# Splitting the last group's projections by tile in a four-layer graph network kernel

## The chip, the cores and the metric

The kernel runs on all 8 cores of one Trainium2 chip. The batch of 128 graphs is divided over the cores, 16 graphs each, and the cores do not talk to each other. The metric is the device time in microseconds of the slowest core, from one launch; the profile shows the slowest core of one execution.

## The reference

Four residual layers over `x` of 128 graphs with 64 nodes and 384 features. Each begins with a layer norm and a relu.

```python
h = relu(layernorm(x)); x = x + L0(h, adj)   # two sublayers of masked graph attention
h = relu(layernorm(x)); x = x + L1(h, adj)   # 12-head attention with an adjacency bias
h = relu(layernorm(x)); x = x + L2(h, adj)   # two sublayers of directed graph convolution
h = relu(layernorm(x)); x = x + L3(h, adj)   # 12-head attention, then an output matrix
# L3:
q, k, v = x @ Wq.T, x @ Wk.T, x @ Wv.T + bv  # 12 heads of 32 features
a = softmax(q k^T * SCALE + adj)             # rows with all scores 0 give 0
out = (a v) @ Wo.T + bo
```

## The kernel before

A core's 1,024 rows (16 graphs of 64 nodes) are cut into 4 **groups** of 256 rows, each of 2 **tiles** of 128 rows (2 graphs). There are 6 phases: two for L0, one for L1 (`att1`), two for L2 (`gcn`), one for L3 (`att3`). So 24 groups pass through the program, numbered 0 to 23; 20 to 23 are those of the last phase, and 23 is `LAST`. The program is software-pipelined by hand. Step g (the bodies `att`, `gcn`, `to_att` and so on, one version for each engine) finishes group g, projects group F = g + 1, and norms and transposes group X = g + 2. Each engine has its own instruction list in the order in which the bodies call the helpers, runs it in that order, and waits on semaphores (`wait_ge`). No scheduler moves anything.

In the last phase a tile goes through this chain, the names in brackets being the helpers:

- TensorE projects the group with float32r matmuls, each product as three (high times high, high times low, low times high), over 3 blocks of 128 features. K and Q are made transposed (`project` with j = 0 to 5, line L652): 54 matmuls with 256 moving columns for both tiles together. V (j = 6, 7, line L655) takes 9 matmuls with 384 columns a tile.
- ScalarE copies K and Q out of PSUM (`a_keep`, L1004), VectorE adds V's bias (`a_nat`, L1262).
- TensorE makes the scores (`a_score`, L705). VectorE scales them and adds the bias (`a_biased`, L1292), takes each row's maximum (`a_top`, L1302) and largest magnitude (`a_absmax`, L1309; it is only used to give rows of zeros a zero).
- GpSimd subtracts the maximum (`a_shift`, L492), ScalarE takes the exponent (`a_exps`, L1010), VectorE sums and inverts (`a_sums`, L1356 to L1360), GpSimd multiplies by the inverse (`a_weigh`, L500). All of it happens in place in `s_sb`, which has one slot for each tile of a group.
- TensorE transposes the probabilities (`a_turn_p`, L720), ScalarE copies them (`a_keep_p`, L1018), TensorE multiplies with V (`a_mix`, L732), ScalarE and VectorE split the result in a high and a low part (`a_keep_o`, L1026, L1368), TensorE multiplies with the output matrix (`a_out`, L756, 9 matmuls a tile), and VectorE adds it to `x` (`a_add_x`, L1388). SyncE stores each tile of `x` when it is added.

Projections and output products share two PSUM banks, which are used in turn. The list `PP_ORDER` says who takes which: for `att3` it is D0 D1 D2 (K and Q, two products each), N0 N1 (V), Y0 Y1 (the output products of the group before). `bank_read` makes TensorE wait until the last user of the same bank has been read. So D0 of a group follows Y0 of the list before it, and its first matmul waits for `a_add_x` of tile 0 of group g - 1.

Because the scores are shifted in place, `a_shift` waits for both reductions, and `a_biased` of the next group waits until the probabilities in its slot have been transposed. In the last two steps this is loosened: with `early` and `moved`, group 23 is shifted by VectorE itself, tile 1 of it into `z_sb`. In step 23, which has nothing to project, `keep_warm` issues transposes of the identity (L817) whose result is not used. The statistics of X (`stats_of`, L1140 to L1147, then `norm_root` on GpSimd and `shift_of` on VectorE) are made in the step in which X is normed, except for groups 20 and 21, which `ahead` moves three steps ahead.

## Time and profile before

| what | us |
|---|---|
| runs of the kernel before | 389.44, 390.32, 419.95 |
| median | 390.32 |
| the profiled execution's own time | 389.44 |
| its span on the slowest core | 387.6 |
| spans of the eight cores | 384.9 to 387.6 |
| step 21 on TensorE, from D0 of group 22 to D0 of group 23 | 330.8 to 350.5 |

The span is the time from the first to the last instruction on that core; the run's own time is 1.84 us more. TensorE is busy for 367.5 us of the span (95%), VectorE for 280.8 (72%), ScalarE for 174.9 (45%), GpSimd for 127.5 (33%). A busy share is an average over stages: what matters is which wait ends last in a stage. In a timeline a row says when a group of instructions began, how long it lasted, and in brackets how long its engine had been idle and who ended that.

### The profile page before, as it was taken

What the parts mean: (1) busy time and instruction counts of PE and PEld (TensorE: products, weight loads), DVE (VectorE), ACT (ScalarE), POOL (GpSimd) and SP (SyncE); (2) the same over time, 40 slices, a digit from 0 to 9 for tenths busy, and PEclk for the clock granted to TensorE, in tenths of its full rate; (3) what the DMA queues carried; (4) which work ended last, traced back from release to release, by engine and by line L of the source; (5) the groups of instructions that cost most, each with busy time, mean ns of one, the idle gap of its engine ahead of it and who ended that gap; (6) DMA issues with size and microseconds to landing.
All of it is one profiled execution on the core that took longest, in us unless ns stands there. A gap on an engine that the chain in (4) does not pass through costs nothing.

```text
span 387.6 us, 9540 instructions; the slowest of 8 cores (384.9 to 387.6 us)
## 1 busy us (share of the span) xinstructions
PE 367.5 (95%) x3758; PEld 326.0 (84%) x3758; DVE 280.8 (72%) x701; ACT 174.9 (45%) x410; POOL 127.5 (33%) x152
## 2 busy tenths in 40 slices
PE   8999999999999999998999999999999969999985
PEld 8889998999898898897877887887787859898875
DVE  4864634455877887969767866779989888977683
ACT  3535744564545447182514624533544452433221
POOL 2120122145453515324420210115534662525240
PEclk9999999999999999999999999999999998999989
DMA  7999411101122001020201022002000000101002
GB/s 180 238 171 280 133 19 44 63 2 23 41 61 61 5 3 52 12 63 1 63 2 55 9 63 61 2 3 52 10 1 3 2 3 2 42 2 43 2 0 83
DMA packets 9404, 18.90 MB, mean 49 GB/s; under 512 B 1936, under 2 KB 6544, under 8 KB 9360
## 3 DMA queue, kind: packets, MB, share of 16 engines
q1 hardware_dynamic: 9072, 18.04, 17.5%
q8 instruction: 30, 0.49, 0.5%
q10 hardware_dynamic: 288, 0.26, 0.2%
q14 instruction: 14, 0.11, 0.1%
HBM read 16.72 MB, written 1.57 MB: 47 GB/s over the span
## 4 chain that ended last, share of the span: by engine, by line
PE 66%; DVE 12%; issue 8%; POOL 5%; ACT 5%; SPq 2%; DMA 2%; DVEq 0%; ACTq 0%; POOLq 0%
PE psum L655 23%; PE psum L652 22%; PE psum L613 3%; PE psum L667 3%; PE psum L756 3%; PE psum L788 2%; PE psum L720 2%; DVE v_x L1262 2%; POOL s_sb L492 2%; DVE s_sb L1292 2%; PE psum L681 2%; PE psum L732 2%; DMA mask<-masks 2%; SPq L395 1%; PE psum L705 1%
## 5 line engine op out<-in xcount | busy, mean ns | idle before, releaser
L655 PE MATMUL psum<-w_hi,h_hi 128*128 128x384 f32 x240 | 87.4, 366 | 1.4 <-DVE turned_or_lin L1399 0.8
L652 PE MATMUL psum<-h_hi,w_hi 128*128 128x256 f32 x288 | 84.2, 293 | 1.2 <-DVE w_hi L1176 0.5
L652 PE MATMUL psum<-h_lo,w_hi 128*128 128x256 f32 x288 | 81.2, 283 | 0.0
L655 PE MATMUL psum<-w_lo,h_hi 128*128 128x384 f32 x240 | 80.9, 338 | 0.0
L652 PE MATMUL psum<-h_hi,w_lo 128*128 128x256 f32 x288 | 80.7, 283 | 0.0
L655 PE MATMUL psum<-w_hi,h_lo 128*128 128x384 f32 x240 | 80.6, 337 | 0.0
L652 PEld LDWEIGHTS psum<-h_hi,w_hi 128*128 128x128 f32 x288 | 54.8, 190 | 9.5 <-issue 7.0
L655 PEld LDWEIGHTS psum<-w_hi,h_hi 128*128 128x128 f32 x240 | 45.4, 189 | 13.8 <-issue 9.2
L652 PEld LDWEIGHTS psum<-h_lo,w_hi 128*128 128x128 f32 x288 | 54.8, 191 | 0.4
L652 PEld LDWEIGHTS psum<-h_hi,w_lo 128*128 128x128 f32 x288 | 54.8, 191 | 0.0
L655 PEld LDWEIGHTS psum<-w_hi,h_lo 128*128 128x128 f32 x240 | 45.5, 190 | 0.0
L655 PEld LDWEIGHTS psum<-w_lo,h_hi 128*128 128x128 f32 x240 | 45.3, 189 | 0.0
L1010 ACT ACTIVATE s_sb<-s_sb 128x768 f32<-128x768 f32 x15 | 12.7, 844 | 61.9 <-POOL s_sb L492 57.3
L1170 DVE TENSOR_TENSOR h_lo<-h_full,h_hi 128x256 fp32r<-128x256 f32 x45 | 24.2, 555 | 21.3 <-ACT h_hi L964 11.7
L950 ACT ACTIVATE z_sb<-x_all,negb,rstd 128x384 f32<-128x384 f32 x32 | 21.1, 707 | 26.0 <-DVE negb L1155 22.7
L974 ACT ACTIVATE turned_or_lin<-psum 128x256 f32<-128x256 f32 x48 | 15.8, 381 | 34.8 <-PE psum L652 34.8
L492 POOL TENSOR_TENSOR s_sb<-s_sb,mx 128x768 f32<-128x768 f32 x14 | 20.5, 1474 | 23.9 <-DVE am L1309 21.9
L1399 DVE TENSOR_TENSOR turned_or_lin<-psum,rows_all 128x384 f32<-128x384 f32 x32 | 17.6, 554 | 13.4 <-PE psum L793 9.8
L1262 DVE TENSOR_TENSOR v_x<-psum,rows_all 64x192 f32<-64x192 f32 x64 | 22.7, 355 | 4.8 <-PE psum L655 2.9
L1191 DVE TENSOR_TENSOR w_lo<-w_raw,w_hi 128x1152 fp32r<-128x1152 f32 x16 | 23.2, 1452 | 0.5 <-ACT w_hi L940 0.4
L447 POOL TENSOR_TENSOR rstd<-ve,halfs 128x2 f32<-128x2 f32 x16 | 11.7, 730 | 35.9 <-DVE ve L1147 35.4
L482 POOL TENSOR_TENSOR y<-y,rows_all 128x384 f32<-128x384 f32 x16 | 17.2, 1075 | 14.6 <-ACT y L992 14.6
(130 smaller groups left out, 698.6 us busy)
## 6 DMA issues: line engine op xcount, KB each, us to landing
w_raw<-w_all SPq DMA_DIRECT2D x16, 576.0 KB, 4.6
rows_all<-v_all SPq DMA_DIRECT2D x15, 192.0 KB, 7.7
w_raw<-w_all SPq DMA_DIRECT2D x9, 192.0 KB, 8.2
out<-x_all SPq DMA_DIRECT2D x8, 192.0 KB, 1.9
x_all<-x_in SPq DMA_DIRECT2D x3, 384.0 KB, 10.7
adjq<-adjs SPq DMA_DIRECT2D x1, 256.0 KB, 6.6
adjt<-adjs SPq DMA_DIRECT2D x1, 256.0 KB, 8.8
adj_n<-adjs SPq DMA_DIRECT2D x1, 256.0 KB, 5.3
```

Source lines behind the costliest of these rows:

```text
L447: nc.gpsimd.tensor_tensor(rstd[:], ve[:], halfs[:, 1], ALU.pow).then_inc(sems["row_rsqrt"], 1)
L482: nc.gpsimd.tensor_tensor(y[:, t], y[:, t], rows(g, r), ALU.mult).then_inc(sems["context_scaled"], 1)
L492: nc.gpsimd.tensor_tensor(s_sb[:, b], s_sb[:, b], mx[:, b].unsqueeze(2).to_broadcast([P, HEADS, S]), ALU.subtract).then_inc(sems["shifted" ...
L652: mm = nc.tensor.matmul(dst, w[:, s_, c, o * P:(o + 1) * P], h[:, c, 0:GT], start=(k == 0), stop=(k == 3 * C - 1))
L655: mm = nc.tensor.matmul(dst, h[:, c, row:row + P], w[:, s_, c], start=(k == 0), stop=(k == 3 * C - 1))
L950: nc.scalar.activation(z_sb[:, t], x_of(X, t), ACT.Identity, bias=negb[:, t:t + 1], scale=rstd[:, t:t + 1]).then_inc(sems["row_normed"], 1)
L974: nc.scalar.activation(n_T[:, c, :, :, side].rearrange("p t a k -> p (t a) k"), bank_of(F, j).rearrange("p (b k) -> p b k", k=S), ACT.Iden ...
L1010: nc.scalar.activation(probs(g, t), probs(g, t), ACT.Exp).then_inc(sems["exps"], 1)
L1170: nc.vector.tensor_tensor(lo, h_full[:, X.par, c], hi.bitcast(F32), ALU.subtract).then_inc(sems["h_low"], 1)
L1191: nc.vector.tensor_tensor(w_lo[:, w_slot(n, m)], w_raw[:, k % NRAW], w_hi[:, w_slot(n, m)].bitcast(F32), ALU.subtract).then_inc(w_lo_set, 1)
L1262: ins = nc.vector.tensor_tensor(v_x[e * S:(e + 1) * S, t, a, :, e * HD:(e + 1) * HD], src[own, f].rearrange("p (i d) -> p i d", d=HD), row ...
L1399: nc.vector.tensor_tensor(lin3[m][:, t], bank_of(F, j), rows(F, m), ALU.add).then_inc(sems["rows_kept"], 1)
```

## The change

- **The last group by tiles.** K, Q and V of group 23 are projected tile by tile (`project_half`), so K and Q take 27 matmuls of 128 moving columns each for each tile. They are taken in the order K0 Q0 N0 K1 Q1 N1, and the scores, softmax and shift of tile 0 come before the projections of tile 1. `keep_half` copies one tile's K or Q in one instruction. V of tile 0 gets a place of its own in `z_all`, which GpSimd clears in step 20.
- **Output products in banks of their own.** The output products of tile 1 of group 22 and of both tiles of group 23 go to PSUM banks 2, 3 and 4, where scores were.
- **Probabilities in their own tile.** For the whole last phase the shift writes to `turned_or_lin`, and exponent, sum, weighing and transposes work there. `a_shift` no longer waits for `a_absmax` but for the transposes of the group before; `a_biased` waits for the shift and not for the transposes; `a_sums` waits for `a_absmax`.
- **Statistics further ahead.** `ahead` now holds for groups 17 to 20, so the statistics of group 22 are made in the crossing step 19 and those of 23 in step 20.
- **Other order in the bodies.** `att` is divided into `att1` and `att3`, and `att3` has bodies of its own for the first step, for step 22 and for step 23. In steps 20 and 21 VectorE does both tiles' `a_biased` and `a_top` ahead of `a_absmax` and both `a_add_x`. In `gcn` TensorE does the two halves of `c_mix` one after the other.

VectorE, from the V copies of tile 0 of group 21 (in step 20) to the first sum of step 21; before, `v_x` is the V copy, `mx` and `am` the two reductions, `x_all` the addition of the output product:

```order
L1292 SCALAR_TENSOR_TENSOR s_sb<-psum,adj_n 128x256 x3
L1262 TENSOR_TENSOR v_x<-psum,rows_all 64x6x32 x4
L1302 TENSOR_REDUCE mx<-s_sb 128x12
L1309 TENSOR_REDUCE am<-s_sb 128x12
L1388 TENSOR_TENSOR x_all<-psum,x_all 128x384
L1292 SCALAR_TENSOR_TENSOR s_sb<-psum,adj_n 128x256 x3
L1388 TENSOR_TENSOR x_all<-psum,x_all 128x384
L1302 TENSOR_REDUCE mx<-s_sb 128x12
L1309 TENSOR_REDUCE am<-s_sb 128x12
L1356 TENSOR_REDUCE sums<-s_sb 128x12
```

And after the change:

```order
L1480 SCALAR_TENSOR_TENSOR s_sb<-psum,adj_n 128x256 x3
L1490 TENSOR_REDUCE mx<-s_sb 128x12
L1447 TENSOR_TENSOR v_x<-psum,rows_all 64x6x32 x4
L1480 SCALAR_TENSOR_TENSOR s_sb<-psum,adj_n 128x256 x3
L1490 TENSOR_REDUCE mx<-s_sb 128x12
L1497 TENSOR_REDUCE am<-s_sb 128x12
L1548 TENSOR_TENSOR x_all<-psum,x_all 128x384 x2
L1515 TENSOR_REDUCE sums<-turned_or_lin 128x12
```

The second `s_sb` row (`a_biased` of tile 1) and its `mx` have moved ahead of the `am` row, and the first `x_all` row has moved behind all three.

ScalarE, from the last copies of K and Q to the first copy of group 23's probabilities, before:

```order
L1004 ACTIVATE k_T<-psum 128x256 x2
L1010 ACTIVATE s_sb<-s_sb 128x768
L1004 ACTIVATE k_T<-psum 128x256
L1004 ACTIVATE q_T<-psum 128x256
L1018 ACTIVATE p_T<-psum 128x512
L1018 ACTIVATE p_T<-psum 128x256
L1004 ACTIVATE q_T<-psum 128x256 x2
L1026 ACTIVATE o_hi<-psum 128x384
L1018 ACTIVATE p_T<-psum 128x512
L1018 ACTIVATE p_T<-psum 128x256
L1026 ACTIVATE o_hi<-psum 128x384
L1010 ACTIVATE s_sb<-s_sb 128x768
```

And after the change:

```order
L1135 ACTIVATE k_T<-psum 128x3x128
L1135 ACTIVATE q_T<-psum 128x3x128
L1141 ACTIVATE turned_or_lin<-turned_or_lin 128x768
L1149 ACTIVATE p_T<-psum 128x512
L1149 ACTIVATE p_T<-psum 128x256
L1135 ACTIVATE k_T<-psum 128x3x128
L1157 ACTIVATE o_hi<-psum 128x384
L1149 ACTIVATE p_T<-psum 128x512
L1149 ACTIVATE p_T<-psum 128x256
L1141 ACTIVATE turned_or_lin<-turned_or_lin 128x768
L1135 ACTIVATE q_T<-psum 128x3x128
L1157 ACTIVATE o_hi<-psum 128x384
```

The six copies of K and Q (two rows of x2 and two single ones) have become four of 3 x 128 columns, and the first exponent of group 23, the last row of the piece before, has moved ahead of the last copy of Q and of the second `o_hi` row.

The core of the diff:

```diff
+LAST_PARTS = "K0 Q0 N0 K1 Q1 Y0 N1".split()
+LAST_PROJECTED = "K0 Q0 N0 K1 Q1 N1".split()
+LAST_KEPT = "K0 Q0 K1 Q1".split()
...
         def ahead(g):
-            return g.kind == "gcn" and g.second and g.p in (1, 2)
+            return (g + 3).third and (g + 3).exists
...
-            if moved(g, t):
-                return z_sb[:].rearrange("p t f -> p (t f)").rearrange("p (h k) -> p h k", k=S)
+            if g.third:
+                return turned_or_lin[:, t * HEADS * S:(t + 1) * HEADS * S].rearrange("p (h k) -> p h k", k=S)
             return s_sb[:, t % 2]
...
         def y_bank(g, t):
+            if g.i == LAST:
+                return psum[:, 3 + t, 0:H]
+            if g.i == LAST - 1 and t == 1:
+                return psum[:, 2, 0:H]
             return pp_bank(g + 1, f"Y{t}")[:, 0:H]
+
+        def v_of(g, t):
+            if g.i == LAST and t == 0:
+                own = z_all[:].rearrange("p g t f -> p (g t f)")[:, 0:2 * PAIRS * (2 * HD + 2)]
+                return own.rearrange("p (a i d) -> p a i d", a=2, i=PAIRS)
+            return v_x[:, t]
+
+        def half_projected(part):
...
                 b = t % 2
                 pool.wait_ge(*step("row_max", g, t))
-                if g.third:
-                    pool.wait_ge(*step("row_absmax", g, t))
-                nc.gpsimd.tensor_tensor(s_sb[:, b], s_sb[:, b], mx[:, b].unsqueeze(2).to_broadcast([P, HEADS, S]),
+                if g.third and not g.lead:
+                    pool.wait_ge(*step("probs_turned", g + -1, 2 * t + 1))
+                nc.gpsimd.tensor_tensor(probs(g, t), s_sb[:, b], mx[:, b].unsqueeze(2).to_broadcast([P, HEADS, S]),
                                         ALU.subtract).then_inc(sems["shifted"], 1)
...
+            def att3(g, F, X):
+                if g.i == LAST:
+                    return
+                a_weigh(g, 0)
+                a_weigh(g, 1)
+                if ahead(g):
+                    norm_root(g + 3)
+                if g.lead:
+                    pool.wait_ge(*step("h_turned", g + -1, C - 1))
+                    nc.gpsimd.memset(v_of(Group(LAST), 0), 0.0).then_inc(last_v_set, 1)
                 a_add(g, 0)
                 a_add(g, 1)
-                if F and not early(F):
-                    a_shift(F, 0)
-                    a_shift(F, 1)
+                a_shift(F, 0)
+                if F.i == LAST:
+                    a_add(F, 0)
+                    a_add(F, 1)
+                    a_weigh(F, 0)
+                a_shift(F, 1)
             def gcn(g, F, X):
...
@@ -657,6 +698,27 @@
                         k += 1
                 mm.then_inc(sems["projected"], 1)
+            def project_half(F, part):
+
+                what, t = part[0], int(part[1])
+                own = slice(t * P, (t + 1) * P)
+                dst, s_ = pp_bank(F, part), w_slot(F.n, "KQN".index(what))
+                hi, lo = h_hi[:, F.par], h_lo[:, F.par]
+                pe.wait_ge(*step("h_low", F, C - 1))
+                pe.wait_ge(*bank_read(F, part))
+                for o in range(1 if what == "N" else C):
+                    k = 0
+                    for c in range(C):
+                        for w, h in ((w_hi, hi), (w_hi, lo), (w_lo, hi)):
+                            if what == "N":
+                                mm = nc.tensor.matmul(dst[:, 0:H], h[:, c, own], w[:, s_, c],
+                                                      start=(k == 0), stop=(k == 3 * C - 1))
+                            else:
+                                mm = nc.tensor.matmul(dst[:, o * P:(o + 1) * P], w[:, s_, c, o * P:(o + 1) * P],
+                                                      h[:, c, own], start=(k == 0), stop=(k == 3 * C - 1))
+                            k += 1
+                mm.then_inc(last_projected, 1)
+
             def n_score(F):
...
@@ -713,6 +778,8 @@
                     pe.wait_ge(*phase_end("context_normed", g.n))
                     pe.wait_ge(*phase_end("context_whole", g.n))
                 pe.wait_ge(*step("biased", g, T - 1))
+                if g.i == LAST - 1 and t == 1:
+                    pe.wait_ge(*step("biased", g + 1, 0))
                 pe.wait_ge(*step("weighed" if g.third else "exps", g, t))
...
+            def before_last(g, F, X):
+                project_half(F, "K0")
+                project_half(F, "Q0")
+                project_half(F, "N0")
+                a_turn_p(g, 0)
+                project_half(F, "K1")
+                a_score(F, 0)
+                a_mix(g, 0)
+                a_turn_p(g, 1)
+                project_half(F, "Q1")
+                a_mix(g, 1)
+                a_score(F, 1)
+                a_out(g, 0)
+                project_half(F, "N1")
+
+            def last(g):
+                a_turn_p(g, 0)
+                a_out(g + -1, 1)
+                a_mix(g, 0)
+                pe.wait_ge(*step("rows_kept", g, 1))
+                keep_warm(pp_index(g, "N1"), 8)
+                a_turn_p(g, 1)
+                a_out(g, 0, range(5))
+                a_mix(g, 1)
+                a_out(g, 0, range(5, 3 * C))
+                a_out(g, 1)
+
+            def att3(g, F, X):
+                if g.lead:
+                    first_att3(g, F, X)
+                    return
+                if g.i == LAST - 1:
+                    before_last(g, F, X)
+                    return
+                if g.i == LAST:
+                    last(g)
+                    return
+                for j in range(5):
+                    project(F, j)
+                a_turn_p(g, 0)
+                project(F, 5)
+                a_mix(g, 0)
+                a_turn_p(g, 1)
+                turn_all(F)
                 project(F, 2 * C)
...
+                c_mix(g, 1)
                 project(F, 0)
-                c_mix(g, 1)
                 project(F, 1)
                 c_score(F)
...
+
+            def before_last(g, F, X):
+                keep_half(F, "K0")
+                keep_half(F, "Q0")
+                a_exps(g, 1)
+                a_keep_p(g, 0)
+                keep_half(F, "K1")
+                a_keep_o(g, 0)
+                a_keep_p(g, 1)
+                a_exps(F, 0)
+                keep_half(F, "Q1")
+                a_keep_o(g, 1)
...
                 dve.wait_ge(*step("scores", F, t))
-                dve.wait_ge(*step("probs_turned", F + -1, 2 * t + 1))
+                if not F.third:
+                    dve.wait_ge(*step("probs_turned", F + -1, 2 * t + 1))
+                elif not F.lead:
+                    dve.wait_ge(*step("shifted", F + -1, t))
...
+                dve.wait_ge(*step("row_absmax", g, t))
                 nc.vector.scalar_tensor_tensor(out=rinv[:, b], in0=am[:, b], scalar=0.0,
                                                in1=sums[:, b], op0=ALU.is_gt, op1=ALU.mult).then_inc(sems["sum_inverse"], 1)
...
+            def first_att3(g, F, X):
+                a_sums(g, 1)
+                shift_of(X)
+                add_x(g + -1)
+                stats_of(g + 3)
+                split_h(F, 0, 1, 2)
+                a_keep_o(g, 0)
+                split_w_lo(g.i - 1)
+                a_nat(F, 0)
+                a_keep_o(g, 1)
+                a_biased(F, 0)
+                a_top(F, 0)
+                a_nat(F, 1)
+                a_biased(F, 1)
+                a_top(F, 1)
+                a_absmax(F, 0)
                 a_add_x(g, 0)
+                a_add_x(g, 1)
+
+            def before_last(g, F, X):
+                a_sums(g, 0)
+                a_absmax(g, 1)
+                a_sums(g, 1)
+                a_nat(F, 0)
+                a_biased(F, 0)
+                a_top(F, 0)
+                a_absmax(F, 0)
+                a_keep_o(g, 0)
+                a_sums(F, 0)
                 a_biased(F, 1)
+                a_top(F, 1)
+                a_keep_o(g, 1)
+                a_absmax(F, 1)
+                a_nat(F, 1)
+
+            def last(g):
+                a_sums(g, 1)
+                last_weigh(g)
+                a_keep_o(g, 0)
+                a_add_x(g + -1, 0)
+                a_add_x(g + -1, 1)
+                a_keep_o(g, 1)
+                a_add_x(g, 0)
                 a_add_x(g, 1)
-                if F:
-                    a_top(F, 1)
-                    a_absmax(F, 1)
+
+            def att3(g, F, X):
...
@@ -1565,13 +1778,18 @@
                     c_variance(g)
                     c_scale(g)
                 split_h(F, 0, 1, 2)
+                if ahead(g):
+                    stats_of(g + 3)
                 a_nat(F, 0)
-                a_soft(F, 0)
+                a_biased(F, 0)
+                a_top(F, 0)
                 a_nat(F, 1)
                 a_biased(F, 1)
-                a_sums(F, 0)
                 a_top(F, 1)
-                a_absmax(F, 1)
+                a_absmax(F, 0)
+                if F.third:
+                    a_sums(F, 0)
+                    a_absmax(F, 1)
             def to_gcn(g, F, X):
                 c_nat(F, 0)
```

## Rows read from the trace of the kernel before

**Rows 1.** Head of the page: the slowest core

```profile
span 387.6 us, 9540 instructions; the slowest of 8 cores (384.9 to 387.6 us)
```

**Rows 2.** Busy time and granted clock by stretch (column PEclk)

```profile
core 1: us, PE busy (x) PEld busy (x) DVE busy (x) ACT busy (x) POOL busy (x), PEclk, DMA share, GB/s
...
319.50:323.50 4.00, 4.00 (x20) 3.75 (x20) 3.15 (x6) 1.86 (x5) 2.56 (x2) 0.58 0.00 0
...
367.70:369.60 1.90, 0.03 (x1) 0.07 (x1) 1.83 (x6) 0.84 (x1) 0.00 (x0) 1.00 0.00 0
369.60:374.60 5.00, 4.85 (x24) 4.35 (x25) 4.83 (x9) 0.03 (x1) 3.65 (x3) 0.66 0.00 0
```

**Rows 3.** VectorE timeline, crossing into the last phase: start us, us, group, idle before

```profile
302.76 1.46 DVE L1262 TENSOR_TENSOR v_x<-psum,rows_all 64x192 f32<-64x192 f32 x4 [0.20 <-issue]
...
315.40 0.95 DVE L1356 TENSOR_REDUCE sums<-s_sb 128x12 f32<-128x768 f32 x1 [0.89 <-ACT s_sb L1010]
...
323.49 1.47 DVE L1262 TENSOR_TENSOR v_x<-psum,rows_all 64x192 f32<-64x192 f32 x4 [0.85 <-PE psum L655]
```

**Rows 4.** VectorE timeline, step 20 into step 21

```profile
326.82 1.47 DVE L1262 TENSOR_TENSOR v_x<-psum,rows_all 64x192 f32<-64x192 f32 x4 [0.27 <-PE psum L655]
...
328.31 0.95 DVE L1302 TENSOR_REDUCE mx<-s_sb 128x12 f32<-128x768 f32 x1
329.19 0.94 DVE L1309 TENSOR_REDUCE am<-s_sb 128x12 f32<-128x768 f32 x1
330.16 0.56 DVE L1388 TENSOR_TENSOR x_all<-psum,x_all 128x384 f32<-128x384 f32 x1
330.63 1.08 DVE L1292 SCALAR_TENSOR_TENSOR s_sb<-psum,adj_n 128x256 f32<-128x256 f32 x3
...
335.46 1.00 DVE L1140 BATCH_NORM_STATS2 stats<-x_all 128x6 f32<-128x384 f32 x2
...
337.03 0.94 DVE L1356 TENSOR_REDUCE sums<-s_sb 128x12 f32<-128x768 f32 x1
...
338.36 0.15 DVE L1155 SCALAR_TENSOR_TENSOR negb<-mv,rstd 128x2 f32<-128x2 f32 x1
```

**Rows 5.** TensorE timeline, middle of step 21

```profile
337.19 0.84 PE L720 MATMUL psum<-mask,s_sb 128*128 128x128 f32 x6 [0.76 <-issue]
```

**Rows 6.** Weight loads of TensorE, start of step 21

```profile
330.77 0.19 PEld L652 LDWEIGHTS psum<-h_hi,w_hi 128*128 128x128 f32 x1 [0.23 <-DVE x_all L1388]
330.88 0.19 PEld L652 LDWEIGHTS psum<-h_lo,w_hi 128*128 128x128 f32 x1
```

**Rows 7.** Chain that ended last, in order of time: start us, us, what

```profile
343.16 0.85 PE psum L732 x24
...
348.09 0.71 PE psum L705 x45
...
350.58 5.57 PE psum L652 x45
...
359.67 0.81 PE psum L720 x6
360.48 1.58 PE psum L655 x9
...
372.04 1.97 PE psum L817 x8
...
377.50 1.29 issue
...
381.30 3.38 PE psum L756 x18
384.77 0.56 DVE x_all L1388
```

**Rows 8.** ScalarE and GpSimd timeline, step 22

```profile
353.76 1.48 POOL L492 TENSOR_TENSOR s_sb<-s_sb,mx 128x768 f32<-128x768 f32 x1 [2.29 <-DVE am L1309]
...
355.27 0.84 ACT L1010 ACTIVATE s_sb<-s_sb 128x768 f32<-128x768 f32 x1 [1.66 <-POOL s_sb L492]
```

More of the change, by code:

```diff
@@ L1481, in gnn, with att1 @@
                 add_x(g)
[L1483 to L1485 removed]
+            def att1(g, F, X):
                 stats_of(X)
[L1487 to L1491 removed]
                 shift_of(X)
```

276 lines of the change are left out of this document (164 added, 112 removed).

## Prediction

> **What bounds the kernel now.** I began with the head of the page: the slowest core's span is 387.6 us [rows 1], and the run's own time was 389.44, so 1.84 us lie around the span. The three runs shown have a median of 390.32, 0.88 above the profiled one. The sum below is made on the span; 2.7 us are added at the end. 2% of the median is 7.8 us, about what a measurement of this kernel can tell from no change.
>
> The chain of waits came next. It stays on TensorE nearly everywhere: 45 projections of step 21 or 22 in 5.57 us without a break, 0.124 us each [rows 7]. Two places are different. In steps 20 and 21 TensorE waits now and then for a VectorE result: D0 of group 22 starts at 330.77 [rows 6], 0.05 us after VectorE ended `a_add_x` of tile 0 (330.16 and 0.56 us) [rows 4]; its weight load names that row as its releaser. So the two engines arrive there together. The other place is the end. Between 372.04, the first warm-keeping transposes, and 381.30, the last output products, TensorE does only two transposes of probabilities and two mixes that anyone uses [rows 7]; just before, it stood for 1.9 us behind V's copy [rows 2].
>
> The granted clock is full except in two stretches, 0.58 over 4.0 us from 319.5 and 0.66 over 5.0 us from 369.6; the second follows directly on the stand of 1.9 us [rows 2].
>
> **Up to step 19.** In `gcn` the two halves of `c_mix` now touch. The second waits for the first to leave the array, some 0.2 us, but one change between kinds of matmul goes. No row shows this pair without a projection between; bounds are -0.1 and +0.3 us for each of 7 steps, and I take 0.
>
> In the crossing step the statistics of group 22 are put ahead of V's copy for group 20, where VectorE had waited only 0.20 us [rows 3]. Such a block takes 1.57 us (335.46 to 337.03) [rows 4]. Behind it stand V's copy and `a_biased` of tile 0, for which the scores of tile 1 wait, so step 20 begins 1.37 us later: +1.4.
>
> **Step 20.** Up to the first addition of `x` in it, VectorE makes up the lateness: the statistics block of this step is gone, -1.57, and the wait of 0.89 us ahead of the second sum fills up [rows 3]. 1.37 - 1.57 - 0.89 = -1.1. Then a block of 1.57 us for group 23 comes in. And V's copy, `a_biased` and `a_top` of tile 1 are now all ahead of `a_add_x` of tile 0: the order shows 1.10 + 0.87 us more in front of it (the durations of the rows at 330.63 and 328.31), +1.97 [rows 4]. D0 of group 22 waits for that addition, since the bank ring is not changed there. The waits before V's two copies, 0.85 and 0.27 us, fill up, -1.12 [rows 3, 4]. -1.1 + 1.57 + 1.97 - 1.12 = +1.3 us. Bounds are 0, if TensorE was what VectorE waited for everywhere, and +2.4, if nothing fills up at the end; I take +1.2, a little under the sum because `a_shift` no longer waits for a reduction (0.88 us, 329.19 less 328.31, shows what one takes).
>
> **Step 21.** The stand of 0.76 us ahead of the first transposes goes [rows 5], because the first sum no longer comes after two reductions. The 1.97 us ahead of `a_add_x` of tile 0 come in again, less 0.27 as in step 20 and less an estimated 0.3 for the statistics block that has gone from the middle of the step, where VectorE mostly had time. 1.97 - 0.27 - 0.76 - 0.3 = +0.6; bounds -0.8 and +1.7. K0 of group 23 then begins at 350.6 + 1.2 + 0.6 = 352.4, where D0 began at about 350.5 (its chain piece at 350.58) [rows 7].
>
> **The last two steps.** First the price of a half. A matmul of 256 moving columns comes every 0.124 us, one of 384 every 0.175 (9 in 1.58) [rows 7]. By columns alone one of 128 would come every 0.07. But each also has its own weights of 128 columns, and at the start of step 21, with nothing in the array, the second weight load begins 0.11 us after the first [rows 6]. With 256 columns loads and streaming fit together in 0.124 us, so they overlap, but two loads do not. So I take 0.115 us for 128 columns. The bounds are the 0.07 of the columns and, as no row has float32r with so few, twice what I take, 0.23. K and Q of group 23 then take 108 x 0.115 = 12.4 us where 54 x 0.124 = 6.7 were: +5.7 us of TensorE.
>
> The Trainium skill (TensorE: Matmul & The Clock Gate, LDWEIGHTS) puts a weight load at its columns over 1.2 GHz, 107 ns for 128, by which the halves would cost an estimated 0.9 us less than taken. The row's 0.11 us agrees with it.
>
> From K0 to N1 on TensorE: four halves 12.4, N0 and N1 3.2, one output product 1.6 (from 18 in 3.38, with its start), two transposes 1.6, two mixes 1.7 and two scores 1.4 [rows 7], and 0.5 of waiting, since `a_turn_p` of tile 1 needs `a_biased` of group 23's tile 0: 22.4 us. The exponents of group 22's tile 1 wait on ScalarE for K0 and Q0, 6.3 us, but its probabilities are needed only after 13 us, and exponent, sum and weighing take 0.84 + 1.33 + 1.48 [rows 4, 8]. Tile 0's chain (`a_biased` to weighing, 1.1 + 0.9 + 1.5 + 0.8 + 1.3 + 1.5 = 7.1 us) lies beside Q1, mix, output product and N1, 7.8 us: hidden, by little.
>
> After N1 the chain is V's copy 1.8 (1.47 and its release), sum 1.33, weighing on VectorE 1.0 (as a reduction over the same elements), transposes 0.8, their copy 0.9 (as an exponent), mix 0.8, two splits 1.1 (each as the addition, 0.56), nine output products 1.7 and the addition 0.6, 10.0 in all [rows 4, 7, 8]. The warm-keeping transposes and the other output products lie beside it. From the last addition to the end are 387.6 - 385.3 = 2.3 us, as before [rows 1, 7]. So 22.4 + 10.0 + 2.3 = 34.7 us, against 387.6 - 350.5 = 37.1 now: -2.4 us. What goes is the 1.9 us stand and about 6 us of filler; 5.7 of it is paid back as halves. I take -2.1, for releases of 0.05 us that I left out.
>
> **Queues and new waits.** On GpSimd `norm_root` of group 22 now stands ahead of the first shift of group 20, but its input is ready 1.5 us before and the maximum comes later than it ends. In step 20 one more and the clearing of `z_all` stand ahead of `a_add` and the shift of group 21, which is due some 6 us later. In step 22 GpSimd does the additions of the bias for group 23 ahead of weighing its tile 0, while the sum is still being made. `a_shift` waits for transposes that ended a step ago; `a_sums` for a reduction that is ahead of it on VectorE itself; the warm-keeping set for V's copy, 1.3 + 1.0 us before the weighed tile can be there. I take 0 for all, and at most the 0.5 us that the sum has already.
>
> **Clock.** Both low stretches of before may go. The one at 319.5 stands behind waits that get shorter; the one at 369.6 behind the 1.9 us stand, which is gone. But the late `a_add_x` makes two new stands, each of 1.5 to 1.9 us, just ahead of D0 of group 22 and of K0 of group 23, like the one that the clock fell after. I put two against two: 0, between -2 and +4.
>
> The sum: +1.2 + 0.6 - 2.1 + 0 = -0.3, a span of 387.3. With 1.84 and 0.88 that is 390.0 us.
>
> **Rivals.**
> - *Cheap halves* (0.15). If the pace is near 0.07, 108 x 0.045 = 4.9 us go, nearly all of them on the path: 385.1 us. For it: the column slope of rows 7. Against: the 0.11 us between loads [rows 6]. The Trainium skill (TensorE: Matmul & The Clock Gate, Back-to-back issue gap) has a sustained pace of about 81 ns a matmul at 128 columns, by which an estimated 3.7 us would go; the trace of before holds no such matmul.
> - *The early part gains* (0.15). If VectorE, freed of the wait in `a_shift`, is never late with `a_add_x`, the terms +1.2 and +0.6 become -0.76 each, as the stand ahead of the first transposes goes in both steps: -1.5 in place of +1.8, 386.7 us. Against: the added 1.97 us is in the instruction order, and TensorE was already released by that row.
> - *The clock* (0.17). Both new stands cost a stretch of 4 to 5 us at about 0.6. At that clock 4.5 us do 2.7 us of work, so 1.8 us go each time, 3.6 us, with nothing won back: 393.6 us, slower than before. It decides when TensorE stands for as long as at 367.7. For it: the row at 367.7 [rows 2]. Against: TensorE stood for as long in step 20 before, in pieces, and lost one stretch only.
> - *Slow halves* (0.05). At 0.23 us each the halves cost 12.4 us more, partly in place of waits: 402 us. For it only that nothing of this shape and type is in the trace.
> - *Both gains together* (0.03): 381.8 us.
>
> **How the numbers follow.** My forecast, no change that can be measured, has 0.45; its own range is 388 to 392. Below 382.5 are the case of both gains and 0.02 of the cheap halves: faster 0.05. Above 398.1 are the slow halves and 0.02 of the clock: slower 0.07. Within 2% are 0.88. The range takes in cheap halves with a small gain in front and the clock with a late step 21: 384 to 396.
>
> **What would show it.** In the profile after: statistics ahead of V's copy in the crossing step and the scores of tile 1 some 1.4 us later; step 21 starting at 331 to 333, with TensorE idle over 1.5 us before it and the addition to `x` as releaser; K0 at 351.5 to 353.5; 27 half matmuls in 3.1 us; no stand of 1.9 us ahead of an output product and no warm-keeping but one set of 8; from K0 to the end 35 us. I am wrong if the halves come every 0.07 or 0.2 us, if step 21 starts before 330.8, or if a low clock lies over K0 and Q0, where it costs twice.

## The result, and the profile after

The changed kernel takes 392.6 us (median of four runs, 392.2 to 392.9) against 390.4 for the kernel before in the same job: 1.0067 times, 95% interval 1.0049 to 1.0086. I had forecast 390.0 and no change. It is 0.7% slower, and the measurement tells that from nothing: I had taken 2%, 7.8 us, as the least that can be told, and the interval is 0.2% to either side.

The head of the page and the part on 40 slices, both of the kernel after; each digit of PEclk is the granted clock in tenths.

```profile
span 390.6 us, 9614 instructions; the slowest of 8 cores (389.1 to 390.6 us)
...
PEclk9999999999999999999999999999999999995899
```

The low clock of 319.5 [rows 2] is gone. Digits of 5 and 8 are left near the end. The same by stretches, core 0, after:

```profile
core 0: us, PE busy (x) PEld busy (x) DVE busy (x) ACT busy (x) POOL busy (x), PEclk, DMA share, GB/s
347.60:349.40 1.80, 0.01 (x1) 0.01 (x1) 1.80 (x4) 0.00 (x0) 1.37 (x1) 1.00 0.00 0
349.40:351.00 1.60, 1.58 (x14) 1.60 (x15) 1.53 (x5) 0.00 (x0) 0.10 (x1) 1.00 0.52 195
351.00:352.00 1.00, 1.00 (x7) 1.00 (x7) 0.93 (x2) 0.00 (x0) 0.86 (x1) 0.52 0.22 81
352.00:360.00 8.00, 8.00 (x39) 8.00 (x39) 0.00 (x0) 0.76 (x2) 0.61 (x1) 0.50 0.00 0
```

TensorE stands for 1.8 us, works at full clock for 1.6 us and then has 1.2 GHz, half of 2.4, for 13.7 us in which it never pauses, until 364.7. The chain of waits, after, shows what lies in it:

```profile
57 pieces in order of time: start us, us, what
...
327.47 0.94 DVE am L1497
328.41 0.48 DVE x_all L1548
...
328.93 5.65 PE psum L693 x45
...
347.87 0.94 DVE am L1497
348.81 0.48 DVE x_all L1548
...
349.42 10.27 PE psum L717 x54
359.69 2.99 PE psum L714 x9
...
363.96 3.37 PE psum L717 x27
...
370.11 2.96 PE psum L717 x27
...
387.80 0.56 DVE x_all L1548
```

L717 is a matmul of K0, Q0, K1 or Q1, L714 one of N0 or N1. At full clock 27 halves take 2.96 us, 0.110 each; K0 and Q0 take 10.27, 0.190 each. From K0 to the end are 390.6 - 349.4 = 41.2 us, where the kernel before took 37.1 from D0 and I had 34.7.

Ahead of it, by the start of the same work in both kernels (slowest core of each): first scores of the crossing step 302.81 before and 300.42 after; from them to the scores of tile 1 2.59 and 4.32; D0 of group 22 at 330.77 and 328.93; the projection of group 23 at 350.49 and 349.42. So -2.4 ahead of the last phase, +1.7 in the crossing, -1.2 to D0, +0.8 in step 21, +4.1 at the end: +3.0 us of span. The rows behind the crossing term, TensorE's timeline, after:

```profile
300.42 0.77 PE L770 MATMUL psum<-k_T,q_T 32*64 32x64 f32 x48 [0.15 <-issue]
304.74 0.78 PE L770 MATMUL psum<-k_T,q_T 32*64 32x64 f32 x48 [1.76 <-DVE s_sb L1480]
```

The cores tell what the -1.2 is. In the kernel before, the low stretch in step 20 lies on six cores; cores 6 and 7 kept the full clock. Cores 1 and 6, before:

```profile
core 1: us, PE busy (x) PEld busy (x) DVE busy (x) ACT busy (x) POOL busy (x), PEclk, DMA share, GB/s
...
318.00:326.00 8.00, 7.21 (x99) 6.86 (x100) 7.08 (x13) 3.54 (x10) 4.06 (x3) 0.79 0.00 0
...
core 6: us, PE busy (x) PEld busy (x) DVE busy (x) ACT busy (x) POOL busy (x), PEclk, DMA share, GB/s
...
318.00:326.00 8.00, 7.42 (x109) 7.03 (x110) 7.90 (x17) 2.95 (x9) 3.66 (x3) 1.00 0.01 2
```

From the scores of tile 1 to D0 the six take 25.2 to 25.4 us and the two 24.1. The changed kernel takes 24.2 on every core. So at the same clock step 20 has not become shorter; the 1.2 us are the low stretch that is gone. At the end it is alike: from K0's place to the end core 6 took 36.1 us before, without the second low stretch, and core 1 took 37.1 with it.

Three things had to be explained: the gain of 2.4 us where I had none, the low clock over K0 and Q0, and whether the halves are worth their price at all.

### The profile page after: what moved, and what is told of

Its sections match the earlier page's. It is cut to its first block and busy times, and to the rows that moved or that the text cites. A ratio compares the mean times of both kernels' runs of the same rounds, so it can differ in the third digit from the quotient of the medians.

```text
span 390.6 us, 9614 instructions; the slowest of 8 cores (389.1 to 390.6 us)
## 1 busy us (share of the span) xinstructions
PE 372.2 (95%) x3790; PEld 334.0 (86%) x3790; DVE 276.0 (71%) x699; ACT 175.4 (45%) x408; POOL 130.3 (33%) x155
## 3 DMA queue, kind: packets, MB, share of 16 engines
HBM read 16.72 MB, written 1.57 MB: 47 GB/s over the span
## 5 line engine op out<-in xcount | busy, mean ns | idle before, releaser
L696 PE MATMUL psum<-w_hi,h_hi 128*128 128x384 f32 x234 | 83.6, 359 | 1.8 <-DVE turned_or_lin L1559 1.3
L693 PE MATMUL psum<-h_hi,w_hi 128*128 128x256 f32 x270 | 79.3, 294 | 2.5 <-DVE x_all L1548 1.5
L696 PE MATMUL psum<-w_lo,h_hi 128*128 128x384 f32 x234 | 78.3, 336 | 0.0
L693 PE MATMUL psum<-h_lo,w_hi 128*128 128x256 f32 x270 | 76.5, 286 | 0.0
L693 PE MATMUL psum<-h_hi,w_lo 128*128 128x256 f32 x270 | 76.3, 285 | 0.0
L693 PEld LDWEIGHTS psum<-h_hi,w_hi 128*128 128x128 f32 x270 | 52.1, 193 | 10.2 <-issue 7.0
L693 PEld LDWEIGHTS psum<-h_hi,w_lo 128*128 128x128 f32 x270 | 52.1, 194 | 0.0
L693 PEld LDWEIGHTS psum<-h_lo,w_hi 128*128 128x128 f32 x270 | 52.0, 193 | 0.1
L1348 DVE TENSOR_TENSOR h_lo<-h_full,h_hi 128x256 fp32r<-128x256 f32 x45 | 24.1, 554 | 21.0 <-ACT h_hi L1087 11.7
L1097 ACT ACTIVATE turned_or_lin<-psum 128x256 f32<-128x256 f32 x48 | 15.8, 381 | 34.9 <-PE psum L693 34.9
L473 POOL TENSOR_TENSOR rstd<-ve,halfs 128x2 f32<-128x2 f32 x16 | 11.7, 731 | 37.5 <-DVE ve L1325 37.1
L1063 ACT ACTIVATE w_hi<-w_raw 128x1152 fp32r<-128x1152 f32 x16 | 19.2, 1199 | 0.0
L1318 DVE BATCH_NORM_STATS2 stats<-x_all 128x6 f32<-128x384 f32 x32 | 16.2, 545 | 4.3 <-DMA x_all<-x_in 4.2
```

Of the source, the lines that this page charges most:

```text
L693: mm = nc.tensor.matmul(dst, w[:, s_, c, o * P:(o + 1) * P], h[:, c, 0:GT], start=(k == 0), stop=(k == 3 * C - 1))
L696: mm = nc.tensor.matmul(dst, h[:, c, row:row + P], w[:, s_, c], start=(k == 0), stop=(k == 3 * C - 1))
L1063: nc.scalar.activation(w_hi[:, w_slot(n, m)], w_raw[:, k % NRAW], ACT.Identity).then_inc(w_hi_set, 1)
L1097: nc.scalar.activation(n_T[:, c, :, :, side].rearrange("p t a k -> p (t a) k"), bank_of(F, j).rearrange("p (b k) -> p b k", k=S), ACT.Iden ...
L1318: nc.vector.bn_stats(stats[:, t], x_of(X, t)).then_inc(sems["row_stats"], 1)
L1348: nc.vector.tensor_tensor(lo, h_full[:, X.par, c], hi.bitcast(F32), ALU.subtract).then_inc(sems["h_low"], 1)
```

## The experiments

All kernels compute the whole reference. Some also make transposes or a maximum that nobody reads. Ratios are to the kernel before in the same job, with 95% intervals.

| kernel | us | ratio | interval |
|---|---|---|---|
| after | 392.59 | 1.0067 | 1.0049 to 1.0086 |
| e1_full | 384.67 | 0.9859 | 0.9843 to 0.9876 |
| e2_nostand | 384.40 | 0.9851 | 0.9836 to 0.9865 |
| e3_both | 382.54 | 0.9802 | 0.9787 to 0.9817 |
| e7_warm | 386.52 | 0.9906 | 0.9891 to 0.9921 |
| e9_full_long | 386.45 | 0.9903 | 0.9884 to 0.9922 |
| e10_two_warm | 392.72 | 1.0071 | 1.0051 to 1.0091 |
| e4_pool | 388.29 | 0.9954 | 0.9938 to 0.9970 |
| e5_cmix | 389.98 | 0.9984 | 0.9971 to 0.9998 |
| e8_stats | 394.11 | 1.0108 | 1.0091 to 1.0126 |
| e14_n0_mid | 400.19 | 1.0250 | 1.0232 to 1.0268 |
| e13_best | 381.09 | 0.9762 | 0.9745 to 0.9779 |
| e15_best_warm | 380.39 | 0.9751 | 0.9728 to 0.9774 |

**No stand, halves kept** (e2_nostand), in step 21 on VectorE:

```diff
                 a_nat(F, 1)
+                a_add_x(g, 0)
                 a_biased(F, 1)
                 a_top(F, 1)
                 a_absmax(F, 0)
-                a_add_x(g, 0)
                 a_add_x(g, 1)
```

> The changed kernel, with the first addition of x of group 22 put ahead of the biased scores of the second tile on VectorE in step 21, so that TensorE's x of group 23 is there sooner and the stand ahead of the projection of 1.8 us falls below 0.6 us; the 128-column halves stay. Theory A: no stand, no low clock: K0 and Q0 take 54 x 0.115 = 6.2 us instead of 10.3 and N0 1.6 instead of 3.0; time 392.6 - 5.4 = 387 us, 0.8% below the kernel before. Theory B: clock near 0.5 for some 12 us again, K0 and Q0 near 10.3 us; time 392 us, as the changed kernel.

384.4 us: all of what theory A expected and 2.6 us more, of which 2.0 are K0's earlier start (18.5 us after D0 in place of 20.5). The granted clock is 1.00 from 346 to 380 us on all eight cores. Its chain of waits:

```profile
348.00 5.98 PE psum L717 x54
...
356.25 2.97 PE psum L717 x27
359.22 0.72 PE psum L770 x45
...
369.86 0.66 PE psum L787 x6
```

So halves alone do not bring the low clock. And the pace is 5.98 / 54 = 0.111 us. K0's first matmul begins at 347.84 on that core, so from K0 to the end are 382.6 - 347.8 = 34.8 us, where I had 34.7.

**Stand kept, no halves** (e1_full) and **neither** (e3_both): in `before_last` on TensorE, with ScalarE's copies and the part lists to match; e3_both has the edit above as well.

```diff
-LAST_PARTS = "K0 Q0 N0 K1 Q1 Y0 N1".split()
+LAST_PARTS = "D0 D1 D2 N0 Y0 N1".split()
...
-                project_half(F, "K0")
-                project_half(F, "Q0")
-                project_half(F, "N0")
+                for j in range(2 * C + 1):
+                    project(F, j)
                 a_turn_p(g, 0)
-                project_half(F, "K1")
                 a_score(F, 0)
```

> The changed kernel, with K and Q of group 23 projected in full-width (256-column) matmuls before the scores of either tile; everything else, the stand of TensorE of about 2 us ahead of this projection too, stays. Theory A (the stand brings the low clock, and it lasts as long as it happened to last in the kernel before after its stand of 1.9 us, 4 to 5 us): a low stretch begins some 1 us into the projection and ends 4 to 5 us later; the tail from the projection's first matmul to the end is near that of before, 37.1 us, so the time is 388 us, 0.6% below the kernel before. Theory B (it is the run of 128-column matmuls that brings or holds the low clock): no stretch below 0.8 longer than 1 us after the projection begins, tail 34 to 35, time 386 us. Theory C (a low stretch behind the stand lasts as long as TensorE works without a break, whatever the width): clock near 0.5 over 12 us of full-width matmuls, 45 of them at 0.2 us, K and Q in some 11 us; time 392 us or more.

> Both edits: K and Q of group 23 in full width and the addition of x ahead of the second tile's biased scores. Theories A and C: full clock throughout, K and Q in 5.6 us, the tail 34 us, time 385 us, 1.3% below the kernel before. Theory B expects the same. If the clock still falls here, neither the stand nor the width is what brings it, and the time stays above 388 us.

The chain of e1_full (slowest core), and its windows behind:

```profile
348.13 0.94 DVE am L1489
349.07 0.48 DVE x_all L1540
...
349.59 6.73 PE psum L693 x54
```

```profile
core 6: us, PE busy (x) PEld busy (x) DVE busy (x) ACT busy (x) POOL busy (x), PEclk, DMA share, GB/s
...
350.00:352.00 2.00, 2.00 (x19) 2.00 (x19) 1.93 (x4) 0.00 (x0) 0.59 (x1) 1.00 0.53 197
```

The stand is there, 1.71 us on every core, and the clock stays full over the projection on all eight. So in this place the stand alone did not do it, nor, in e2_nostand, did the halves alone. That is no rule: on cores 1, 4 and 7 of e1_full itself the clock fell near 306 us for 3.4 us, behind the stand of 1.8 us in the crossing step, with scores and 256-column projections following. e3_both had 382.5 us where 385 was expected, 1.9 less than e2_nostand: halves, and the order that goes with them, cost that much even at full clock.

**Transposes in the stand** (e7_warm with 12, e10_two_warm with 2):

```diff
+                pe.wait_ge(*step("biased", g, T - 1))
+                keep_warm(2, 12)
                 project_half(F, "K0")
```

> The changed kernel, with twelve more of its own warming transposes (their results are read by nobody) on TensorE in the stand ahead of the projection of group 23, behind the wait for the second tile's biased scores. Theory A: the stand of 1.8 us shrinks to about 1 us in pieces below 0.6 us, the clock stays at 1.00 over K0, Q0 and N0, time 387 us, 0.8% below the kernel before. Theory B: the clock is near 0.5 for 12 us all the same, time 392 to 393 us.

> The changed kernel with two warming transposes (0.12 us each, read by nobody) at the start of the stand ahead of K0: TensorE stands about 1.55 us instead of 1.80, halves behind it. If the length of the stand decides, with its bound between 1.71 and 1.80 us, the clock stays at 1.00 over K0, Q0 and N0, and the time is 386.5 us, as with twelve transposes. If the halves bring it behind any stand of over a microsecond, the clock falls as in the changed kernel and the time is 392.5 us.

Twelve leave 0.49 us of standing: 386.5 us, clock 1.00 on all cores from 346 us on. K0 begins at 349.50, no earlier than in the changed kernel, so the 6.1 us between the two times (6.3 of trace, 34.9 against 41.2 from K0 to the end) are the price of the low clock. Two leave 1.57 to 1.59 us, and the clock falls on six of eight cores. Core 1 and core 3 of e10_two_warm (counts of matmuls in brackets):

```profile
core 1: us, PE busy (x) PEld busy (x) DVE busy (x) ACT busy (x) POOL busy (x), PEclk, DMA share, GB/s
...
352.00:362.00 10.00, 10.00 (x45) 10.00 (x45) 0.51 (x1) 1.72 (x3) 0.46 (x1) 0.50 0.00 0
...
core 3: us, PE busy (x) PEld busy (x) DVE busy (x) ACT busy (x) POOL busy (x), PEclk, DMA share, GB/s
...
352.00:362.00 10.00, 10.00 (x127) 9.84 (x126) 3.08 (x8) 3.08 (x6) 4.18 (x4) 1.00 0.01 2
```

The same instructions behind stands of 1.58 and 1.59 us, on one chip in one execution: core 1 has a span of 390.5 us, core 3 one of 384.7. So the length of the stand does not decide alone, and the bound between 1.71 and 1.80 us that I had supposed is refuted. Nor is it a matter of certain cores and their data: by their spans and mean clocks in the other three executions, four, five and five cores fell, and every core but core 6 did both at least once.

**Full width behind a longer stand** (e9_full_long): e1_full with, on VectorE ahead of `a_absmax`,

```diff
+                nc.vector.tensor_reduce(am_more[:, :], s_sb[:, t % 2, 0:HEADS // 2], AX.X, ALU.max,
+                                        apply_absolute_value=True)
```

> The kernel with K and Q of group 23 in full width and the stand kept, with one more maximum over half the heads (its result is read by nobody) on VectorE in the stand: 0.47 us more, so TensorE stands 2.2 us instead of 1.71. If what decides is the length of the stand alone (1.71 us with full width kept the clock, 1.80 us with halves lost it), the clock falls to 0.50 within 2 us of the projection's first matmul, and it is seen whether it lasts some 4 to 5 us (then full-width matmuls end it and halves do not) or 12 to 13 us as over the halves: time 384.7 + 0.5 + 2.5 = 387.5 us in the first case, some 391 in the second. If it is the halves that bring the low clock behind such a stand, the clock stays at 1.00 here and the time is 385.2 us.

The stand is 2.17 us, and the clock falls on three of eight cores, 0, 5 and 7. Core 0:

```profile
351.00:352.00 1.00, 1.00 (x8) 1.00 (x7) 0.93 (x4) 0.00 (x0) 0.39 (x1) 0.52 0.66 254
352.00:354.00 2.00, 2.00 (x11) 2.00 (x11) 0.39 (x1) 0.93 (x3) 1.08 (x1) 0.50 0.00 0
354.00:355.00 1.00, 1.00 (x9) 1.00 (x9) 0.50 (x1) 0.47 (x1) 0.00 (x0) 0.77 0.00 0
355.00:356.00 1.00, 1.00 (x11) 1.00 (x10) 0.85 (x3) 0.11 (x1) 0.00 (x0) 1.00 0.00 0
```

On all three it is back after 3.4 us (for core 0: 0.96 + 2 + 0.46), under the same uninterrupted projections. In the changed kernel it stayed away for 10.2 us on five cores and 13.7 on three. The expected cases had all cores alike; what came is the first of them on three cores. 3.4 us at half clock are 1.7 us of work lost; the three cores' spans, 383.8 to 384.5, lie 1.4 to 2.5 above those of the other five, against 6.1 for the stretch over halves. So a fall needs no halves; what they had in this place was falls on more cores and far longer ones.

**N0 between K0 and Q0** (e14_n0_mid), to see whether wide matmuls end the low clock:

```diff
-LAST_PARTS = "K0 Q0 N0 K1 Q1 Y0 N1".split()
+LAST_PARTS = "K0 N0 Q0 K1 Q1 Y0 N1".split()
```

> The changed kernel with N0 (9 matmuls of 384 columns) put between K0 and Q0 (27 matmuls of 128 columns each) instead of behind both; the stand ahead of K0 and all the work stay. Theory (behind a stand the clock falls, and the 128-column matmuls hold it low until wide ones come): it falls 1 to 2 us into K0, and ends during N0 or within 2 us of its end, so some 3 to 5 us earlier than in the changed kernel, by 359 us of the trace at the latest; Q0 runs at 0.11 us each again: time 390 to 391 us. Rival (a low stretch behind a stand lasts 10 to 13 us here by itself, whatever runs): it still ends at 361 to 364 us, time 392.6 us. Second rival (with wide ones near, it does not fall at all): 387 us.

The time, 400.2 us, answers to none. Two banks are taken in turn, so K1 now shares N0's and waits for V's copy, which on VectorE stands behind a sum. TensorE's timeline, core 7:

```profile
368.18 0.45 PE L717 MATMUL psum<-h_hi,w_hi 128*128 128x128 f32 x1 [2.93 <-DVE z_all L1447]
```

Cores with full clock by then wait 3.56 us and have a second low stretch over K1. The first stretch can still be read. It ends at 355.6 to 358.0 on six cores and at 360.0 on core 0, against 361.7 to 364.7 after; N0 lies between 353.0 and 358.4, depending on the core. Core 3 and core 7:

```profile
core 3: us, PE busy (x) PEld busy (x) DVE busy (x) ACT busy (x) POOL busy (x), PEclk, DMA share, GB/s
...
355.00:356.00 1.00, 1.00 (x6) 1.00 (x6) 0.00 (x0) 0.00 (x0) 0.00 (x0) 0.71 0.00 0
356.00:358.00 2.00, 2.00 (x20) 2.00 (x20) 0.00 (x0) 0.00 (x0) 0.00 (x0) 1.00 0.04 8
...
core 7: us, PE busy (x) PEld busy (x) DVE busy (x) ACT busy (x) POOL busy (x), PEclk, DMA share, GB/s
...
355.00:358.00 3.00, 3.00 (x11) 3.00 (x11) 0.00 (x0) 0.49 (x1) 0.00 (x0) 0.50 0.00 0
358.00:372.00 14.00, 11.07 (x52) 10.70 (x52) 2.69 (x7) 1.98 (x4) 3.38 (x3) 0.50 0.01 1
```

On seven cores the stretch ends during N0 or at most 1.6 us behind it. In the changed kernel N0 runs some 5 us later, from 359.2 to 363.2, and there too every stretch ends during it or at most 2.0 us behind it. The end moved with N0. But on core 7 N0 passes without effect, and the stretch lasts until after K1. What else decides, core by core, stays open.

**The shift on GpSimd** (e4_pool): the kernel before with one part of the change alone, in the steps of L1 (`att1`).

```diff
                a_add(g, 0)
+                if not g.third:
+                    a_shift(F, 0)
                a_add(g, 1)
-                if F and not early(F):
+                if not g.third:
+                    a_shift(F, 1)
+                elif F and not early(F):
                     a_shift(F, 0)
                     a_shift(F, 1)
```

> The kernel before with one part of the change alone: on GpSimd, in every step of the first phase, the shift of the next group's first tile is put between the two additions of a step instead of behind both. Theory (the gain of 1.3 us by 170 us and of 2 us by 211 us is this edit's, and the time of before is set by the late shift): span 387.6 - 1.5 to 2.0 = 385.8 us, ratio 0.995 to 0.997. Rival (it comes from another edit, or from where cores fell in the clock of that run): ratio 0.999 to 1.001.

388.3 us, ratio 0.9954: the theory. GpSimd's timeline on core 1, before and then after:

```profile
161.66 1.02 POOL L513 TENSOR_TENSOR x_all<-x_all,o_n 128x384 f32<-128x384 f32 x1 [7.05 <-DVE o_n L1376]
162.63 2.90 POOL L492 TENSOR_TENSOR s_sb<-s_sb,mx 128x768 f32<-128x768 f32 x2
```

```profile
158.54 1.47 POOL L518 TENSOR_TENSOR s_sb<-s_sb,mx 128x768 f32<-128x768 f32 x1 [4.79 <-DVE mx L1490]
160.84 1.01 POOL L539 TENSOR_TENSOR x_all<-x_all,o_n 128x384 f32<-128x384 f32 x1 [0.82 <-DVE o_n L1536]
162.75 1.48 POOL L518 TENSOR_TENSOR s_sb<-s_sb,mx 128x768 f32<-128x768 f32 x1 [0.90 <-DVE mx L1490]
```

Before, GpSimd stood for 7.05 us behind an addition that was not ready, with the shift of tile 0 queued behind it. After, the shift begins 4 us earlier. The first scores of the crossing step on core 1: 302.81 before, 300.38 with this edit, 300.60 after. As means of eight cores they are at 302.63, 300.70 and 300.55, so nearly the whole early gain is this edit's. Only 1.6 to 1.8 us of it reach the time. One reason is that the low stretch in step 20 lasts 6.8 us on four cores here, where it lasted 3.4 before: 26.3 to 26.5 us from the scores of tile 1 to D0.

**The pair of mixes** (e5_cmix): the kernel before, `c_mix` of both tiles together.

```diff
                 c_mix(g, 0)
-                project(F, 0)
                 c_mix(g, 1)
+                project(F, 0)
```

> The kernel before with one other part of the change alone: in the second phase's steps the two mixes of the last group stand together ahead of the next group's first projections, instead of one projection between them. The traces of before and after give 0.07 us less for each of seven steps, so 0.5 us, ratio 0.9987; my prediction had it at nothing. If it is nothing, 0.9995 to 1.0005 and the 0.07 comes from elsewhere.

0.9984, interval 0.9971 to 0.9998. That holds the 0.5 us expected as well as 0.1. The traces are finer. The steps of L2, from 213.05 to 302.81 on core 1 before, take 89.74 to 89.81 us on the eight cores before and 89.48 to 89.61 here. So the pair is worth 0.2 us.

**Statistics of group 22 at the end of the crossing step** (e8_stats), and `norm_root` behind both shifts on GpSimd:

```diff
                 split_h(F, 0, 1, 2)
-                if ahead(g):
-                    stats_of(g + 3)
                 a_nat(F, 0)
...
                 if F.third:
                     a_sums(F, 0)
                     a_absmax(F, 1)
...
+                if ahead(g):
+                    stats_of(g + 3)
```

> The changed kernel with the statistics of group 22's x put at the end of the crossing step on VectorE instead of ahead of V's copy (their square root on ScalarE behind them too). Theory: the wait of TensorE for the second tile's biased scores shrinks by the 1.4 to 1.7 us that the statistics take there, and the stand ahead of group 22's first projection grows by as much of it as the step does not hide: between 0 and -1.5 us on the time, 391.1 to 392.6 us, the clock over K0 to N0 unchanged near 0.50. Rival: the statistics at the end delay group 22's split and the whole step by their length, 394 us.

394.1 us, the rival's number. The stand at the scores of tile 1 goes (they follow the first after 2.61 us, as before). But VectorE now has the statistics ahead of the second sum of step 20, and GpSimd has `norm_root` (0.70 us) and its wait for them ahead of the first weighing. TensorE's timeline, core 0:

```profile
314.55 0.84 PE L787 MATMUL psum<-mask,turned_or_lin 128*128 128x128 f32 x6 [2.07 <-POOL turned_or_lin L526]
```

From the scores of tile 1 to D0 are 27.5 us on cores 0 to 4, where the clock fell behind this stand for 3.4 us, and 26.5 on cores 5 to 7, where it did not, against 24.2 in the changed kernel. So the later place costs 2.3 us here and 1.0 more where the clock falls; 1.7 of it come back in the crossing.

**The parts that pay, put together** (e13_best: the changed kernel with e3_both's edits and the same addition moved in step 20; e15_best_warm: ten transposes more ahead of the second mix of group 22).

> The changed kernel with K and Q of group 23 in full width, and the addition of x ahead of the biased scores of the next tile in both steps, 20 and 21, so that neither stand (1.5 us ahead of group 22's projection, 1.8 us ahead of group 23's) is left. The kernel with the second stand alone removed took 382.5 us. Theory: 1.0 to 1.5 us less, 381.0 to 381.5 us, ratio 0.976 to 0.978. Rival (the stand ahead of group 22 only moves to the next wait, the turned scores or the second tile's): 382.5 us.

> The kernel without either stand and with full-width K and Q (381.1 us), with ten warming transposes (0.12 us each, read by nobody) in front of group 22's mix of the second tile, where TensorE stands 1.5 us for the low part of the heads; behind that stand the clock fell to 0.50 for 3 to 4 us on three of eight cores, the slowest one among them. Theory (work in the stand keeps the clock up here as the twelve transposes did ahead of K0): no core below 0.9 between 358 and 370 us, the slowest core's span 379.3 - 1.5 = 377.8 us, time 379.5 us, ratio 0.972. Rival (the transposes only delay the mix, or the clock falls elsewhere): 381 us or more.

e13_best came out as expected, 381.1 us. With the addition moved, D0 comes 22.5 us after the scores of tile 1 on every core, in place of 24.2. On three of eight cores the clock still fell to 0.50 behind the stand for the low part of the heads. e15_best_warm keeps it at 1.00 there, from 311 to 376 us on every core, but gains 0.7 us, not 1.6: with TensorE fed, the chain goes over GpSimd.

```profile
358.87 1.47 POOL turned_or_lin L518
360.34 1.92 POOL x_all L536 x2
...
362.75 1.48 POOL turned_or_lin L526
```

Its interval overlaps that of e13_best. They are 2.4 and 2.5% below the kernel before, and 3% below the changed one.

## Why the prediction was wrong, step by step

- *Up to step 19.* The pair of mixes: near 0, as taken (-0.2). The shift on GpSimd: missing from the sum, and from the list of the change above. My list of queues had the steps of L3 only, and I did not go through the same lines of L1. With the pair it is worth -2.4 us of trace, 1.6 to 1.8 of time alone.
- *Crossing.* +1.4 forecast, +1.7 in the trace. The step was right.
- *Step 20.* The +1.2 for D0 holds the +1.4 of the crossing, so between the two I had -0.2. At full clock it is +0.1 (24.2 us against 24.1 on the two cores that kept the clock before). The stand ahead of D0 came as said, 1.5 us, with the addition as releaser. The measured -1.2 holds 1.3 us won by the low stretch that is gone, which belongs to the term of the clock. The 1.10 and 0.87 us that I took from two rows are 1.08 and 0.95 in them; that changes nothing.
- *Step 21.* +0.6 forecast, +0.8 measured. It began at 328.93, before the 330.8 that I had named as a sign of being wrong.
- *Price of a half.* 0.115 us taken, 0.110 to 0.111 measured (e2_nostand). This was the step with the widest bounds. The Trainium skill (TensorE: Matmul & The Clock Gate, LDWEIGHTS), with 107 ns for such a load, is near this; its pace of about 81 ns (same page, Back-to-back issue gap), named beside the rival of cheap halves, is not what these float32r matmuls with a load each do.
- *The last two steps.* 34.7 us from K0 to the end forecast, 34.8 in e2_nostand and 34.9 in e7_warm, both at full clock. N1's last product and the addition lie where the sum had them, so the order of the chain was right. The gain is smaller than the forecast -2.1, though: the 37.1 us that I compared with held a low stretch, and at full clock the kernel before took 36.1. Of the 2.2 us, 1.2 are the new order and 1.0 is that stretch.
- *Clock.* This is the step that failed. I put two stretches lost against two won, 0. Both old ones went, which gave back 1.3 and 1.0 us. Of the two new stands, that ahead of D0 cost nothing: no core fell behind it. That ahead of K0 cost 6.3 us of trace (41.2 from K0 to the end, against 34.9 in e7_warm). Since the sum had the 1.0 us in its -2.1, the term that it put at 0 was -1.3 + 6.3 = +5.0, above my bound of +4. I priced a stretch by the old ones, 4 to 5 us long in my windows and 3.4 us by finer ones, which ran under matmuls of 384 columns and transposes. I did not ask what would run in the new one. The rival of the clock, 393.6 us, was nearest in time, but for two short stretches and with nothing won back; the "where it costs twice" of my last paragraph was the better reading.

The sum with the measured terms: -2.4 + 1.7 + 0.1 - 1.3 + 0.8 - 2.2 + 6.3 = +3.0 us of span, which is what the two profiled spans differ by. That the forecast missed by 2.6 us and not by 5 is luck: a gain that I had overlooked stood against a loss that I had priced at nothing.

There was a third new stand, which the paragraph on the clock left out although the crossing term made it: 1.8 us ahead of the scores of tile 1 in the crossing step. On cores 5 and 6 of the changed kernel the clock fell behind it for 3.4 us. It cost nothing there: D0 came 24.2 us after those scores on these cores too, since it waits for VectorE's addition. In e8_stats, which has not this stand, no core fell in this place.

The Trainium skill (TensorE: Matmul & The Clock Gate, HAM oscillation) describes bursts of about 2 us with waits of 3 to 5 us between them, ahead of each of which the clock falls, and advises to group the work so that TensorE stays busy. This case differs: a stand of 1.8 us behind 18 us of work was enough. Nor did steady work by itself bring the clock back soon: 8 us without a pause (352 to 360, 8.00 busy) ran at half clock throughout.

## What to carry to other kernels

Ask of every stand ahead of a long burst on TensorE not only how long it is but what follows it: a stand of 1.7 us cost nothing ahead of 256-column matmuls here, one of 2.2 us cost 1.4 to 2.5 us on three cores, and one of 1.8 us cost 6 us ahead of 128-column ones. Look at all cores, also in the kernel before: the one that kept the clock shows what a step takes without the low stretch, and a term compared with a core that lost it counts the clock as work. Before a projection is halved so that its first half can be used sooner, compare when the scores really start: 9.6 us after the projection's start in full width (e3_both), 11.2 in halves (e2_nostand). And on an engine that takes its queue in order, go through every place where a change swaps two calls, in each phase; the largest gain of this change was in such a swap that I had passed over.

## What the runs showed of the hardware

- Behind a stand of 1.79 to 1.82 us followed by 128-column matmuls the clock fell to 1.2 GHz on 8 of 8 cores (after), 7 of 8 (e8_stats) and 8 of 8 (e14_n0_mid); behind 1.57 to 1.59 us on 6 of 8 (e10_two_warm). Behind 1.71 us followed by 256 columns it fell on none, behind 2.17 us on 3 of 8.
- Behind the stand of 1.75 to 1.83 us in the crossing step, with scores and 256-column matmuls following, it fell on 39 of 80 cores (ten kernels that have it), each time for 3.4 us. Behind the 1.52 us ahead of D0 it fell on none of 72 (nine kernels).
- Once low, it stayed so for 3.4 us under 256 columns, for 3.4 or 6.8 us in the mixed work of step 20 (before, e4_pool, e5_cmix) and for 10.2 to 13.7 us under K0 and Q0 in halves, with TensorE busy all the time. On core 7 of e14_n0_mid it lasted 27 us, with a stand of 2.9 us in it. Halves without a stand ran 9 us at full clock.
- After, the fall comes 0.4 to 2.4 us after the work has begun again, at another moment on each core, though the stands are alike to 0.02 us.
- At the low clock a 128-column matmul comes every 0.21 us (39 in 8 us), against 0.111.

What makes one core fall and its neighbour not, behind the same stand and the same work, was not found. The moment at which a stand comes differs from core to core and was not varied by itself, so it stays a possible cause.
